# First-stage attention: float32 probabilities times V replaced by float32r products of high and low parts; the expert gather with two plain transfers in place of an accumulating one

### What is the reference?

```python
def attention(qkv_in, qkv_w, pos):          # 16 heads of 16
    ...
    scores = jnp.einsum('bqhd,bkhd->bhqk', q, k) / np.sqrt(HD)
    mask = jnp.tril(jnp.ones((l, l), dtype=bool))
    scores = jnp.where(mask, scores, jnp.float32(-1e+30))
    p = jax.nn.softmax(scores, axis=-1)
    o = jnp.einsum('bhqk,bkhd->bqhd', p, v)
    ...
def _L0_ffn_ref(x, W_gate, b_gate, W_e, b_e):
    ...
    y = jnp.take_along_axis(y_all, top_idx[..., None], axis=2)   # TOP_K = 2
    return y.mean(axis=2)
...
x = x + jnp.tanh(g_xattn[0]) * _L0_xattn_ref(_layernorm(x, axis=-1), ...)
x = x + jnp.tanh(g_ffn[0]) * _L0_ffn_ref(_layernorm(x, axis=-1), ...)
x = x + jnp.tanh(g_xattn[1]) * _L1_xattn_ref(...)
x = x + jnp.tanh(g_ffn[1]) * _L1_ffn_ref(...)
```

### What was edited?

In the first attention V is kept as two float32r parts side by side: ScalarE writes the high part, VectorE the rest (new step vlo). The turned probabilities are split as well: ScalarE copies them to a float32r tile (high), VectorE subtracts that from PSUM (low_probs). For each key tile there are two products: the high probabilities with both parts of V at once (32 rows of output), and the low probabilities with the high part of V (16 rows; in the first of a batch's tiles with both). The outputs are then 32 rows, and the turn back is a matmul with a constant (two identities one above the other), which adds the two halves, in place of a transpose. In the gather both experts' rows go to buffers of their own, with no accumulation in the transfer, and VectorE adds them one after the other; GpSimd's first rstd moves ahead in its order.

```diff
--- before.py
+++ after.py
@@ -132,10 +132,11 @@
         ks = r0.take("ks", [P, NH0, 4, HD0], F32R)
         qT = r0.take("qT", [P, 2, NH0 // 2, P], F32R)
         kT = r0.take("kT", [P, NH0 // 2, KR * P], F32R)
-        V0 = r0.take("V0", [P, KR, NH0, HD0], F32)
+        V0s = r0.take("V0s", [P, KR, NH0, 2, HD0], F32R)
         Pb = r0.take("Pb", [P, 4, S], F32)
-        PT = r0.take("PT", [P, 2, S], F32)
-        OT0 = [r0.take(f"OT{j}", [HD0, 2, P], F32) for j in range(2)]
+        PT = r0.take("PT_hi", [P, 2, S], F32R)
+        PTl = r0.take("PT_lo", [P, 2, S], F32R)
+        OT0 = [r0.take(f"OT{j}", [2 * HD0, 2, P], F32) for j in range(2)]
         smin = r0.take("smin", [P, TB, NH0], F32)
         rsum = r0.take("rsum", [P, TB, NH0], F32)
         rinv = r0.take("rinv", [P, TB, NH0], F32)
@@ -173,13 +174,14 @@
         cosb = r0.take("cosb", [P, NT, HD0 // 2], F32)
         sinb = r0.take("sinb", [P, NT, HD0 // 2], F32)
         nsinb = r0.take("nsinb", [P, NT, HD0 // 2], F32)
+        back0 = r0.take("back0", [2 * HD0, HD0], F32)
 
 
 
 
         STAGES = [("stats", 0, -21, 1), ("rstd", 0, -20, 1), ("norm", 0, -19, 1), ("hT", 0, -18, 2),
                   ("y", 0, -15, (0,)), ("y", 0, -14, (1,)), ("yst", 0, -13, 1), ("yrs", 0, -12, 1), ("yn", 0, -11, 1),
-                  ("ynT", 0, -9, 2), ("qkv", 0, -8, (0,)), ("qkv", 0, -7, (1,)), ("rope", 0, -7, 1),
+                  ("ynT", 0, -9, 2), ("qkv", 0, -8, (0,)), ("qkv", 0, -7, (1,)), ("rope", 0, -7, 1), ("vlo", 0, -6, 1),
                   ("hi", 0, -6, 1), ("lo", 0, -5, 1), ("lo2", 0, -4, 1), ("qT", 0, -3, 2), ("kT", 0, -2, 2),
                   ("yT", 0, 24, 1), ("od", 0, 25, 1), ("ab", 0, 26, 1), ("dl", 0, 26, 1), ("z", 0, 27, 1), ("pos", 0, 28, 1),
                   ("e1", 0, 29, 1), ("soft", 0, 30, 1), ("u", 0, 31, 1), ("decay", 0, 31, 1), ("A", 0, 32, 1),
@@ -217,7 +219,7 @@
                 turns += 1
                 written[bk] += 1
                 before = read_[bk]
-                read_[bk] += READERS[name]
+                read_[bk] += 2 if (name, part) == ("qkv", 1) else READERS[name]
                 uses[name, s, n, part] = bk, written[bk], before, read_[bk]
 
         order = {}
@@ -235,8 +237,8 @@
         s_const, s_cdve, s_cact = sem("pool_constants"), sem("vector_constants"), sem("scalar_constants")
         s_st, s_mv, s_ve, s_rs, s_h = [sem(n) for n in "x_stats x_meanvar var_plus_eps rstd_ready normed".split()]
         s_qr, s_hi, s_lo, s_lo2 = [sem(n) for n in "roped stack_hi stack_lo stack_lo_copied".split()]
-        s_S, s_sm, s_p, s_pt, s_pts, s_pv, s_ot, s_ob, s_ri, s_ya = [
-            sem(n) for n in ("scores masked probs probs_turned turned_probs_copied pv "
+        s_S, s_sm, s_p, s_pt, s_ph, s_pts, s_pv, s_ot, s_ob, s_ri, s_ya = [
+            sem(n) for n in ("scores masked probs probsT_product probsT_hi probsT_lo pv "
                              "outputs_copied outputs_turned sums_inverted att_done").split()]
         NAMES = "yst ymv yve yrs yn pos e1 ln r1 r2 r3 sp g1 g2 g3 q1 q2 h3".split()
         sm = [{k: sem(f"{k}_{s}") for k in NAMES} for s in range(2)]
@@ -386,7 +388,7 @@
 
             def angles():
                 need("trig_and_small")
-                act.wait_ge(s_cdve, 13)
+                act.wait_ge(s_cdve, 14)
                 act.activation(sinb[:], ang[:], ACT.Sin).then_inc(s_cact, 1)
                 act.activation(cosb[:], turn[:], ACT.Sin).then_inc(s_cact, 1)
                 act.wait_ge(s_cact, 3)
@@ -433,7 +435,7 @@
                 src, done = reads(act, "qkv", 0, n, 1)
                 if n >= KR:
                     act.wait_ge(s_pv, TB * NH0)
-                act.activation(V0[:, n % KR], src[:, 0:H].rearrange("p (h d) -> p h d", d=HD0), ACT.Copy).then_inc(done, 1)
+                act.activation(V0s[:, n % KR, :, 0, :], src[:, 0:H].rearrange("p (h d) -> p h d", d=HD0), ACT.Copy).then_inc(done, 1)
 
             def hi(s, n, part):
                 act.wait_ge(s_qr, n + 1)
@@ -459,11 +461,18 @@
                 act.activation(Pb[:, u % 4, 0:nk], Pb[:, u % 4, 0:nk], ACT.Exp, scale=-1.0,
                                bias=smin[:, n % TB, h:h + 1], accum_out=rsum[:, n % TB, h:h + 1]).then_inc(s_p, 1)
 
+            def high(u):
+                nk = (u // NH0 % TB + 1) * P
+                act.wait_ge(s_pt, u + 1)
+                if u >= 2:
+                    act.wait_ge(s_pv, u - 1)
+                act.activation(PT[:, u % 2, 0:nk], bank[2 + u % 2][:, 0:nk], ACT.Copy).then_inc(s_ph, 1)
+
             def outputs(g):
                 act.wait_ge(s_pv, 2 * g + 2)
                 if g >= 2:
                     act.wait_ge(s_ob, g - 1)
-                act.activation(OT0[g % 2][:].rearrange("p h q -> p (h q)"), bank[4][0:HD0, 0:2 * P], ACT.Copy
+                act.activation(OT0[g % 2][:].rearrange("p h q -> p (h q)"), bank[4][0:2 * HD0, 0:2 * P], ACT.Copy
                                ).then_inc(s_ot, 1)
 
             def yT(s, n, part):
@@ -524,6 +533,8 @@
                 u = slot - 5
                 if 0 <= u < U and u % 2 == 1:
                     outputs(u // 2)
+                if 0 <= slot - 3 < U:
+                    high(slot - 3)
                 if 0 <= slot - 1 < U:
                     probs(slot - 1)
                 if slot == -14:
@@ -551,7 +562,7 @@
             def y(s, n, part):
                 k = 3 - s
                 if n == 0 and s == 0 and part == 0:
-                    pe.wait_ge(s_cdve, 3)
+                    pe.wait_ge(s_cdve, 4)
                 if part == 0:
                     all_copied(pe, "hT", s, n)
                 dst, done = writes(pe, "y", s, n, part)
@@ -630,8 +641,14 @@
                 o = bank[4]
                 cols = slice(u % 2 * P, u % 2 * P + P)
                 for c in range(t + 1):
-                    ins = pe.matmul(o[0:HD0, cols], V0[:, (n - t + c) % KR, h, :], PT[:, u % 2, c * P:c * P + P],
-                                    start=c == 0, stop=c == t)
+                    V = V0s[:, (n - t + c) % KR, h]
+                    steps = [(o[0:2 * HD0, cols], V.rearrange("p s d -> p (s d)"), PT), (o[0:HD0, cols], V[:, 0, :], PTl)]
+                    last = c == t
+                    if t == 0:
+                        steps = [(o[0:2 * HD0, cols], V.rearrange("p s d -> p (s d)"), PTl)] + steps[:1]
+                    for dst, vals, pt in reversed(steps) if last and t else steps:
+                        ins = pe.matmul(dst, vals, pt[:, u % 2, c * P:c * P + P], start=c == 0 and pt is (PT if t else PTl),
+                                        stop=last and pt is PT)
                 ins.then_inc(s_pv, 1)
 
             def turn_back(g):
@@ -639,8 +656,8 @@
                 pe.wait_ge(s_ot, g + 1)
                 for e in range(2):
                     h = 2 * g % NH0 + e
-                    ins = pe.transpose(bank[4][:, 2 * P + h * HD0:2 * P + h * HD0 + HD0], OT0[g % 2][:, e, :],
-                                       ident[0:HD0, 0:HD0])
+                    ins = pe.matmul(bank[4][:, 2 * P + h * HD0:2 * P + h * HD0 + HD0], OT0[g % 2][:, e, :], back0[:],
+                                    start=True, stop=True)
                 ins.then_inc(s_ob, 1)
 
             def yT(s, n, part):
@@ -731,6 +748,7 @@
                 dve.wait_ge(s_const, 14)
                 dve.wait_ge(s_w, EARLY)
                 const(dve.tensor_copy(identr[:], ident[:]))
+                const(dve.tensor_tensor(back0[:], ident[0:2 * HD0, 0:HD0], ident[0:2 * HD0, HD0:2 * HD0], ALU.add))
                 for s in range(2):
                     k = 3 - s
                     const(dve.tensor_tensor(wblk[s][:], bc(rw[s][:].rearrange("p k o -> p (k o)"), 2, HP),
@@ -753,7 +771,7 @@
 
                 const(dve.scalar_tensor_tensor(out=turn[:], in0=ang[:], scalar=-1.0, in1=ang[:], op0=ALU.mult, op1=ALU.min))
                 const(dve.tensor_scalar(turn[:], turn[:], np.pi / 2, None, ALU.add))
-                assert count == 13
+                assert count == 14
 
             def stats_(s, n, part):
                 dve.wait_ge(s_x[n], 16)
@@ -787,6 +805,12 @@
                     v = yn[s][:, o * H:o * H + H]
                     ins = dve.tensor_scalar(v, v, ymv[s][:, o, 0:1], yrstd[s][:, o:o + 1], ALU.subtract, ALU.mult)
                 ins.then_inc(sm[s]["yn"], 1)
+
+            def vlo(s, n, part):
+                    bk, _, before, _ = uses["qkv", 0, n, 1]
+                    dve.wait_ge(s_read[bk], before + 1)
+                    dve.tensor_tensor(V0s[:, n % KR, :, 1, :], bank[bk][:, 0:H].rearrange("p (h d) -> p h d", d=HD0),
+                                      V0s[:, n % KR, :, 0, :].bitcast(F32), ALU.subtract).then_inc(s_read[bk], 1)
 
             def rope(s, n, part):
                 half = HD0 // 2
@@ -832,12 +856,11 @@
                 dve.tensor_tensor_reduce(Pb[:, u % 4, 0:nk], bank[u % 2][:, 0:nk], causal[:, S - nk:S], -1.0, 3e38,
```

(48 more changed lines are left out.)

### What did one profiled run look like?

One profiled execution on the slowest core, in us unless ns is written; L12 is line 12 of the kernel. 1 busy time (PEld: TensorE's weight loads), 2 busy tenths in 40 slices (PEclk: granted clock), 3 DMA queues, 4 the chain that ended last, 5 costly groups with the idle time before them and its releaser, 6 DMA issues. The chain is left out here.

```text
span 2655.5 us, 37330 instructions
## 1 busy us (share of the span) xinstructions
PE 2323.3 (87%) x12822; PEld 1807.3 (68%) x12822; DVE 2041.9 (77%) x3538; ACT 1775.2 (67%) x4059; POOL 240.4 (9%) x231
## 2 busy tenths in 40 slices
PE   6999898965499994999998999994299999999998
PEld 4555555532377773888886888883277778778777
DVE  4556666644488877899997999996987988989875
ACT  3555555532377763889887889896776766767754
POOL 1111111121200004001010001002200000000000
PEclk8789789967699995999997999996599999999999
DMA  9000000000755626000001000000000000000003
GB/s 320 1 1 1 1 1 1 1 1 2 293 208 185 224 85 181 1 1 1 1 1 44 1 9 9 1 9 24 16 21 20 21 20 21 21 25 21 21 9 127
DMA packets 33918, 129.64 MB, mean 49 GB/s; under 512 B 5466, under 2 KB 7539, under 8 KB 29060
## 3 DMA queue, kind: packets, MB, share of 16 engines
q1 hardware_dynamic: 29124, 110.49, 11.9%
q0 software_dynamic: 4608, 16.78, 2.0%
HBM read 161.33 MB, written 40.89 MB: 76 GB/s over the span
## 5 line engine op out<-in xcount | busy, mean ns | idle before, releaser
L1347 DVE CUSTOM_DVE_ANT_0 a_probs<-psum,mask 128x1024 f32<-128x1024 f32 x256 | 310.5, 1214 | 53.8 <-PE psum L1243 53.7
L1356 DVE TENSOR_TENSOR a_PT_lo<-psum,a_PT_hi 128x512 fp32r<-128x512 f32 x512 | 328.7, 683 | 14.2 <-ACT a_PT_hi L1158 14.1
L1158 ACT ACTIVATE a_PT_hi<-psum 128x512 fp32r<-128x512 f32 x512 | 277.1, 592 | 84.4 <-PE psum L1255 83.9
L1148 ACT ACTIVATE a_probs<-a_probs,a_smin 128x1024 f32<-128x1024 f32 x256 | 294.6, 1151 | 23.2 <-DVE a_smin L1347 23.2
L1255 PE MATMUL psum<-ident,a_probs 128*128 128x128 f32 x2048 | 277.5, 278 | 17.3 <-DVE a_PT_lo L1356 15.6
L1255 PEld LDWEIGHTS psum<-ident,a_probs 128*128 128x128 f32 x2048 | 234.3, 142 | 66.8 <-issue 32.8
L1272 PE MATMUL psum<-a_PT_hi,a_V 128*64 128x256 f32 x1024 | 278.1, 299 | 1.4 <-DVE a_PT_lo L1356 1.4
L1813 DVE TENSOR_TENSOR We_lo<-We_raw,We_hi 128x2048 fp32r<-128x2048 f32 x92 | 209.8, 2292 | 60.2 <-ACT We_hi L1647 60.0
L1272 PE MATMUL psum<-a_PT_lo,a_V 128*32 128x256 f32 x1024 | 236.2, 280 | 0.0
L1647 ACT ACTIVATE We_hi<-We_raw 128x2048 fp32r<-128x2048 f32 x92 | 176.0, 1918 | 78.6 <-PE psum L1716 55.3
L1965 ACT ACTIVATE f_v<-f_raw,f_inv 128x128 f32<-128x128 bf16 x512 | 156.1, 390 | 45.0 <-PE psum L2077 37.9
(11 more groups left out here) (296 smaller groups left out, 5131.1 us busy)
## 6 DMA issues: line engine op xcount, KB each, us to landing
We_raw<-in_we SPq DMA_DIRECT2D x92, 1024.0 KB
f_raw<-in_w SPq DMA_DIRECT2D x56, 256.0 KB, 2.6
e_hs<-e_slots SPq DMA_DIRECT2D x23, 512.0 KB, 3.4
e_results<-e_y SPq DMA_DIRECT2D x23, 512.0 KB, 2.6
X<-in_x SPq DMA_DIRECT2D x8, 512.0 KB, 8.5
out_x<-X SPq DMA_DIRECT2D x8, 512.0 KB, 2.6
f_x<-out_x SPq DMA_DIRECT2D x8, 512.0 KB, 7.2
out_x<-f_x SPq DMA_DIRECT2D x8, 512.0 KB
```

Of the source, the lines that this page charges most:

```text
L1148: act.activation(Pb[:, w % NPB, :], Pb[:, w % NPB, :], ACT.Exp, scale=-1.0, bias=smin[:, n % 2, h:h + 1], accum_out=rsum[:, n % 2, h:h + 1 ...
L1158: act.activation(PTh[j][:, 4 * half:4 * half + 4, h % 2, :], bank[4 + half].rearrange("p (c q) -> p c q", q=P), ACT.Copy).then_inc(done, 1)
L1347: dve.tensor_tensor_reduce(Pb[:, w % NPB, :], sc, mask[:, n % TB], -1.0, 3e38, ALU.add, ALU.min, smin[:, n % 2, h:h + 1]).then_inc(s_m, 1)
L1356: dve.tensor_tensor(PTl[j][:, c, h % 2, :], bank[4 + half].rearrange("p (c q) -> p c q", q=P), PTh[j][:, c, h % 2, :].bitcast(F32), ALU.su ...
```

### How long did it take before?

| what | value |
|---|---|
| median of 3 runs | 2657.56 us (2655.55 to 2660.04) |
| profiled execution: its time, its span | 2657.56 us, 2655.5 us |
| TensorE (PE) busy over the span | 2323.3 us (87%) |
| TensorE weight loads (PEld) | 1807.3 us (68%) |
| VectorE (DVE) busy | 2041.9 us (77%) |
| ScalarE (ACT) busy | 1775.2 us (67%) |
| GpSimd (POOL) busy | 240.4 us (9%) |
| mean granted TensorE clock | 0.91 |

### What did the forecast say?

The prediction took TensorE to bound the first stage, up to about 530 us. Its terms: net -16 us on TensorE, +9 for waits, +4 at the gather, summed to -3 us, 2654 us, range 2636 to 2674.

### What happened to the run time?

Change in run time: +0.97%.

The changed kernel took 2682.03 us (median, 2672.87 to 2685.56), against 2657.56 us before; the ratio is 1.0097, with a 95% interval of 1.0077 to 1.0116, so 20 to 31 us slower (the ratio takes in more executions than the two medians, which are 24.5 us apart). The forecast was 2654 us, range 2636 to 2674.

The account below looks back on a forecast made before the run.

Parts of the forecast that it names:

- the hand-over gives back 8 to 10 us in waits: First stage: ScalarE's copy of the turned probabilities delays subtraction, product and output copy; TensorE loses 8 to 10 us waiting.
- the products save 33 us: First stage, probabilities times V: 640 single float32r passes free 26 us at full clock, about 33 with the slow parts.
- the turn back adds 17 us: First stage, turning outputs back: a true float32 product, four instructions for two, adds about 0.27 us x 64 = 17 us.
- the gather costs 4 us: Gather at 1002 to 1047 us: adds cost about 11 us on VectorE against some 6 us idle, +4 us.
- The way to slower that was named: First stage: products no closer than 0.10 us save under 10 us, dearer turn back and hand-over stay; 2672 us, slower 0.27.

### Why was the prediction wrong?

The forecast was 3 us faster; the kernel became 26 us slower (1.0097 of before, 1.0077 to 1.0116). It named the right parts, cheaper products against a dearer turn back, a longer hand-over and more adds at the gather. But as they act in the change all four terms had the wrong size, all to the same side; the granted clock, which moved with them, was taken as fixed, and the wait was expected in the wrong place.

**The main cause** is what was added around the products: the hand-over of the turned probabilities (17 to 21 us) and the dearer turn back of the outputs (11 to 21 us), against a saving by the products of 16 to 20 us. The attention is 12 us slower by that, and the gather adds 7 us. With only the hand-over changed (ScalarE copies the turned probabilities, VectorE subtracts, TensorE waits for both) the kernel took 1.0079 of before, 21 us more; with only the turn back made a true float32 product, 11 us more. Taken out of the change one at a time, each turns the loss of the attention (12 us) into a gain: without the hand-over the kernel is 5 us faster than before (0.9981), without the dearer turn back 9 us faster (0.9966). These two runs price the steps and are no replacements: the first leaves out the low part of the probabilities and counts the high part twice, the second leaves out the low part of V.

**Step "the hand-over gives back 8 to 10 us in waits": mis-sized, 17 to 21 us.** As idle time the figure was close: TensorE's idle time in the stage grew by 9.3 us with the change, and by 8.0 with the hand-over alone. In part that is luck, as it is a balance of waits that fell and a new one that was not foreseen. What was missed is the clock. In the traced execution with the hand-over alone TensorE ran the same instructions as before and was busy 25 us longer for them, at a granted clock of 0.81 instead of 0.86 (a longer share at 1.2 GHz). That execution was the slowest of four, 33 us above before in the stage; over the four, the clock can account for at most some 12 of the 21 us (an estimate from their mean clocks), and the fastest was still 11 us slower than before with a clock that had not fallen. On this point the page "TensorE: Matmul & The Clock Gate" of the Trainium skill, in Part 1 under "What's actually happening", says that "the default state is throttled, and activity releases the throttle"; for this pair of runs the rows agree in direction, 51.5 us idle for 43.4 and the clock at 0.81 for 0.86. The sum of idle time does not order the other runs: without the dearer turn back TensorE was idle 69.4 us at 0.82, with it 50.1 us at 0.76.

**Where the wait sat was wrong too.** It was expected at the copy of the outputs by ScalarE. That wait fell, from 24.0 to 17.4 us; a new one of 18.6 us (21.8 over the whole stage), which is not among the waits of before, appeared at a small transpose of the state update, whose input VectorE prepares behind the subtraction in its order. It is largest where that subtraction waits for ScalarE (16.4 us with the hand-over alone), small with both steps on VectorE (6.0) and absent with the copy alone on ScalarE. But it is not the price by itself: with it at 23.8 us and the turn back as before, the kernel was faster than before. With the copy alone moved to ScalarE the kernel lost 19 us, with both steps left to VectorE 20 us, and with the two together 21, so the two costs do not add up. They have no single wait in common: with two steps the turned probabilities were ready a median 1.6 to 1.7 us after their turn, against 1.0 before; with the copy alone on ScalarE they were ready after 0.8 us, and it was the outputs' copy behind it that TensorE waited for, 35.0 us instead of 24.0. That each acts through the fixed order of work of an engine fits these waits, but no run moved a step within that order, so it is not shown.

**Step "the products save 33 us": right by the instruction, not by the stage.** Where the clock is high they follow 0.06 us apart for 0.11, a little better than the 0.07 of the forecast, and 640 of them at 0.05 us are 32 us. Part of that went back as clock: with the attention of the change, issuing all products twice, 640 more instructions or 38 us of work at 0.06, cost 16 us (8 to 24), and the clock of the stage rose from 0.76 to 0.85. By that measure halving the passes is worth about 16 us here; from the single parts (21 + 11 - 12) it is 20. The page "FP8 and Floating Point Precision" of the Trainium skill (TensorE Precision Notes) gives true float32 four passes through the array; the trace agrees, with two instructions 0.11 us apart, 0.22 us in all, for a float32 product and 0.06 us for one float32r instruction.

**Step "the turn back adds 17 us": 11 us alone, 21 us in the change.** The term was too small by its own rows: 0.63 us for 0.29 is 0.34 us, and times 64 that is 22 us, where the forecast took 0.27 us. From one start to the next the turn back went from 0.22 to 0.54 us at the high clock, 20 us for 64, and it takes longer still at the low clock (1.03 us for 0.61). Put into the kernel before, a part of it filled time in which TensorE had waited (its idle time fell by 7.6 us), which fits the 11 us; in the change it weighs fully.

**Step "the gather costs 4 us": 7 us.** The new gather alone took 1.0027 of before, 7 us. The adds are as forecast, 11.5 us more on VectorE (23.0 for 11.6 us), but the wait for the accumulating transfers that they replace was smaller than the 6 us assumed: VectorE stood idle for it 4.3 us in all, and another 1.4 us was GpSimd's own. 11.5 less 4.3 is 7.2 us. The forecast's own terms, 11 and 6, gave 5 us, not 4.

**The way to slower that was named** was not the one that came: the products were to come no closer than 0.10 us, and they came to 0.06. Its time does not follow from its terms either. A saving of 10 us against 17, 9 and 4 is 20 us more, 2678 us and not 2672, outside the stated range. That this is near the measured 2682 us is luck.

Left open is what exactly lets the clock down in each place. The runs show it lower in each of the three kernels with another hand-over and unchanged work on TensorE (0.81, 0.81 and 0.82 for 0.86 in their traced executions), and rising when passes are added; they do not separate the idle time from the passes as its cause, as both change in the change itself.

### What carries over to other kernels?

Price a change to the bounding engine's work also by what it does to the steps between that engine's instructions: a copy that becomes copy and subtraction, or moves to another in-order queue, cost 20 us here, in a stage of 470, although no engine but it is near its limit. Look at the granted clock of the stage before counting on fewer passes: where it was already mixed, as here (0.86), it moved with the hand-over and with the number of passes, and the same instructions then took longer. And a small product need not be cheap: turning 16 columns back as a true float32 product (four instructions for two) cost 11 to 21 us, a third to two thirds of the 32 us that the whole change of precision could save.

### What did the runs show of the hardware?

- More work on TensorE went with a higher clock: 640 more float32r products left its busy time where it was (442.8 us for 441.6) with the clock at 0.85 for 0.76. Unchanged work took 25 us longer at 0.81 for 0.86. Both are pairs of single traced executions; over all executions the 640 products cost 16 us.
- The clock stayed low through stretches that are recorded as busy: 9.39 and 10.00 of 10 us at 0.50.
- In the kernel before, an indirect gather with accumulation held GpSimd 1.6 us per transfer (1540 to 1746 ns), a plain one 0.96 us (937 to 1104 ns), and the accumulating ones landed up to 15.3 us after their issue, the plain ones up to 9.0 us (8.8 us in the changed kernel). Dropping the accumulation still did not pay, as the add came back to VectorE at 1.28 us.
